# Query and maxima transfers of a decoder layer's routed attention, issued by ScalarE or by SyncE

### What is the reference?

```python
q = heads(Wq, bq); k = heads(Wk, bk); v = heads(Wv, bv)      # 16 heads of 16
q_norm = q / jnp.linalg.norm(q, axis=-1, keepdims=True)
q_scaled = (q_norm + query_embedding[None]) * jax.nn.softplus(temperature)[None]
attn = jnp.einsum('bhqd,bhkd->bhqk', q_scaled, k) / math.sqrt(hd)
attn = jax.nn.softmax(attn, axis=-1)
h = jnp.einsum('bhqk,bhkd->bhqd', attn, v)
...
out = h * masked_gates.sum(axis=-1, keepdims=True)           # gates from softmax(h @ Wr.T + br), top 3
return out @ Wp.T + bp
```

### Which lines change?

In ScalarE's list the four `stack_q` steps of batch 1 follow the copy `fqT:1:0` that fills `fq_high`, ahead of `m_exp:0:6`; they leave SyncE's list. All `m_turn` transfers, of both batches, leave SyncE's list and are issued by ScalarE at the end of its own `m_turn` step, after a wait for the copy's end. Batch 0's `stack_q` and all `stack_k` stay with SyncE. The helper `stack` takes the engine as an argument. TensorE's, VectorE's and GpSimd's lists are unchanged.

```diff
@@ ORDER["scalar"]
-        m_exp:0:2 m_exp:0:3 squares:1:0 m_turn:0:3 fk:1:0 m_exp:0:4 m_exp:0:5 m_values:0:1 fqT:1:0 m_exp:0:6
-        m_values:0:2 m_exp:0:7 m_turn:1:0 m_values:0:3 m_turn:1:1 m_exp:1:0 m_exp:1:1 m_turn:1:2 hT:0:0 m_values:1:0
...
+        m_exp:0:2 m_exp:0:3 squares:1:0 m_turn:0:3 fk:1:0 m_exp:0:4 m_exp:0:5 m_values:0:1 fqT:1:0 stack_q:1:0
+        stack_q:1:1 stack_q:1:2 stack_q:1:3 m_exp:0:6 m_values:0:2 m_exp:0:7 m_turn:1:0 m_values:0:3 m_turn:1:1
...
@@ ORDER["sync"]
-        stack_q:0:3 stack_k:0:3 m_turn:0:0 m_turn:0:1 m_turn:0:2 m_turn:0:3 stack_k:1:0 stack_k:1:1 stack_k:1:2
-        stack_q:1:0 stack_q:1:1 stack_q:1:2 stack_k:1:3 m_turn:1:0 stack_q:1:3 m_turn:1:1 m_turn:1:2 m_turn:1:3
-        norm3:0:0 norm3:1:0
...
+        pack:1:3 z2:0:0 stack_k:0:0 stack_q:0:0 stack_q:0:1 stack_k:0:1 stack_k:0:2 stack_q:0:2 stack_q:0:3 stack_k:0:3 stack_k:1:0 stack_k:1:1 stack_k:1:2 stack_k:1:3 norm3:0:0 norm3:1:0
@@
+        def stack(engine, dst, high, low, low_row, i, done, low_done):
+
+            for j in [*(j for j in range(PARTS) if j != low_row), low_row]:
+                if j == low_row:
+                    engine.wait_ge(*low_done)
+                part = low if j == low_row else high
+                engine.dma_start(dst[j:P:PARTS + 1, 2 * i:2 * i + 2, :].bitcast(F32),
+                                 part[2 * D3 * i:2 * D3 * (i + 1), :, :].bitcast(F32)).then_inc(done, 16)
@@ SyncE
-                    elif name == "m_turn":
-
-                        sp.wait_ge(m_row_done, b * QUADS + i + 1)
-                        sp.dma_start(fq_parts[b][P // 2 - 1:P:P // 2, 2 * i:2 * i + 2, :].bitcast(F32)
-                                     .rearrange("e k (t n) -> e (k t) n", t=T),
-                                     m_row[:, i % 2, :].bitcast(F32)).then_inc(m_stacked[i], 16)
@@ ScalarE
                         nc.scalar.activation(m_row[:, i % 2, :], ring.bank(*step)[0:8, 0:P], ACT.Copy)\
                             .then_inc(m_row_done, 1)
+                        act.wait_ge(m_row_done, n + 1)
+                        act.dma_start(fq_parts[b][P // 2 - 1:P:P // 2, 2 * i:2 * i + 2, :].bitcast(F32)
+                                      .rearrange("e k (t n) -> e (k t) n", t=T),
+                                      m_row[:, i % 2, :].bitcast(F32)).then_inc(m_stacked[i], 16)
+                    elif name == "stack_q":
+
+                        act.wait_ge(parts_set, b + 1)
+                        act.wait_ge(fq_high_done, b + 1)
+                        stack(act, fq_parts[b], fq_high, fq_low, 2, i, q_stacked[i], (fq_low_done, b + 1))
```

More of the change, by code:

```diff
@@ L134 @@
         m_turn:0:0 cross_scores:1:0 cross_turn:1:0 m_exp:0:0 m_exp:0:1 m_turn:0:1 m_values:0:0 m_turn:0:2 x2T:1:0
-        m_exp:0:2 m_exp:0:3 squares:1:0 m_turn:0:3 fk:1:0 m_exp:0:4 m_exp:0:5 m_values:0:1 fqT:1:0 m_exp:0:6
-        m_values:0:2 m_exp:0:7 m_turn:1:0 m_values:0:3 m_turn:1:1 m_exp:1:0 m_exp:1:1 m_turn:1:2 hT:0:0 m_values:1:0
-        m_exp:1:2 m_exp:1:3 m_turn:1:3 m_exp:1:4 m_exp:1:5 m_values:1:1 gate_exp:0:0 m_exp:1:6 m_exp:1:7
-        m_values:1:2 m_values:1:3 hT:1:0 gate_exp:1:0
+        m_exp:0:2 m_exp:0:3 squares:1:0 m_turn:0:3 fk:1:0 m_exp:0:4 m_exp:0:5 m_values:0:1 fqT:1:0 stack_q:1:0
+        stack_q:1:1 stack_q:1:2 stack_q:1:3 m_exp:0:6 m_values:0:2 m_exp:0:7 m_turn:1:0 m_values:0:3 m_turn:1:1
+        m_exp:1:0 m_exp:1:1 m_turn:1:2 hT:0:0 m_values:1:0 m_exp:1:2 m_exp:1:3 m_turn:1:3 m_exp:1:4 m_exp:1:5
+        m_values:1:1 gate_exp:0:0 m_exp:1:6 m_exp:1:7 m_values:1:2 m_values:1:3 hT:1:0 gate_exp:1:0
     """,
@@ L146 @@
     "sync": """
-        load:0:0 xT:0:0 pack:0:0 pack:0:1 load:0:1 pack:0:2 load:0:2 load:0:3 pack:0:3 pack:1:0 pack:1:1 load:0:4
-        pack:1:2 cT:0:0 pack:1:3 z2:0:0 stack_k:0:0 stack_q:0:0 stack_q:0:1 stack_k:0:1 stack_k:0:2 stack_q:0:2
-        stack_q:0:3 stack_k:0:3 m_turn:0:0 m_turn:0:1 m_turn:0:2 m_turn:0:3 stack_k:1:0 stack_k:1:1 stack_k:1:2
-        stack_q:1:0 stack_q:1:1 stack_q:1:2 stack_k:1:3 m_turn:1:0 stack_q:1:3 m_turn:1:1 m_turn:1:2 m_turn:1:3
-        norm3:0:0 norm3:1:0
+        load:0:0 xT:0:0 pack:0:0 pack:0:1 load:0:1 pack:0:2 load:0:2 load:0:3 pack:0:3 pack:1:0 pack:1:1 load:0:4 pack:1:2 cT:0:0
+        pack:1:3 z2:0:0 stack_k:0:0 stack_q:0:0 stack_q:0:1 stack_k:0:1 stack_k:0:2 stack_q:0:2 stack_q:0:3 stack_k:0:3 stack_k:1:0 stack_k:1:1 stack_k:1:2 stack_k:1:3 norm3:0:0 norm3:1:0
     """,
@@ L413, in _ @@
                         sp.dma_start(ident[:, :], identity).then_inc(ident_loaded, 16)
[L415 to L422, removed]
                 for name, b, i in order["sync"]:
@@ L471, in _ @@
                         sp.wait_ge(fk_high_done, b + 1)
-                        stack(fk_parts[b], fk_high, fk_low, 1, i, k_stacked[i], (fk_low_done, b + 1))
+                        stack(sp, fk_parts[b], fk_high, fk_low, 1, i, k_stacked[i], (fk_low_done, b + 1))
                     elif name == "stack_q":
@@ L476, in _ @@
                         sp.wait_ge(fq_high_done, b + 1)
-                        stack(fq_parts[b], fq_high, fq_low, 2, i, q_stacked[i], (fq_low_done, b + 1))
-                    elif name == "m_turn":
-                        sp.wait_ge(m_row_done, b * QUADS + i + 1)
-                        sp.dma_start(fq_parts[b][P // 2 - 1:P:P // 2, 2 * i:2 * i + 2, :].bitcast(F32)
-                                     .rearrange("e k (t n) -> e (k t) n", t=T),
-                                     m_row[:, i % 2, :].bitcast(F32)).then_inc(m_stacked[i], 16)
+                        stack(sp, fq_parts[b], fq_high, fq_low, 2, i, q_stacked[i], (fq_low_done, b + 1))
                     elif name == "norm3":
```

### What did one profiled run look like?

One profiled execution on the slowest core, in us unless ns is written; L12 is line 12 of the kernel. 1 busy time (PEld: TensorE's weight loads), 2 busy tenths in 40 slices (PEclk: granted clock), 3 DMA queues, 4 the chain that ended last, 5 costly groups with the idle time before them and its releaser, 6 DMA issues.

```text
span 192.0 us, 3907 instructions; the slowest of 8 cores (186.9 to 192.0 us)
## 1 busy us (share of the span) xinstructions
PE 169.2 (88%) x1256; PEld 125.5 (65%) x1256; DVE 129.3 (67%) x397; ACT 100.9 (53%) x289; POOL 67.1 (35%) x108
## 2 busy tenths in 40 slices
PE   7839969499999799999999999889899678798897
PEld 2539856268788678988677989667486344554562
DVE  0349999534978955694588587678948589416572
ACT  4236419909759799024888662223567412666200
POOL 8106367903805666264373690300320100000101
PEclk9999999969999999999999999999999999969999
DMA  5999647993050180043510011334001433000101
GB/s 135 258 292 276 193 98 154 303 331 104 0 109 5 37 129 6 2 87 76 108 59 0 3 32 38 86 81 98 2 4 46 101 89 83 15 3 3 39 15 55
DMA packets 17043, 17.09 MB, mean 89 GB/s; under 512 B 1856, under 2 KB 16256, under 8 KB 17024
## 3 DMA queue, kind: packets, MB, share of 16 engines
q1 hardware_dynamic: 17024, 16.85, 35.0%
HBM read 8.95 MB, written 0.52 MB: 49 GB/s over the span
## 4 chain that ended last, share of the span: by engine, by line
PE 43%; DVE 14%; SPq 13%; DMA 11%; ACT 8%; issue 8%; POOL 3%; ACTq 0%; DVEq 0%
SPq L421 10%; DMA v<-in_w_qkv 4%; PE y_bank L682 4%; PE bank L654 4%; PE bank L666 4%; PE bank L621 4%; DMA qk_t<-qk_rot 4%; PE y_bank L607 4%; POOL qk_rot L515 3%; DVE wqkv_low L1070 3%; PE bank L801 3%; DVE rope_sin L1131 2%; PE bank L565 2%; PE bank L736 2%; PE bank L593 2%
## 5 line engine op out<-in xcount | busy, mean ns | idle before, releaser
L523 POOL TENSOR_SCALAR probs<-probs,row_inv 128x128 f32<-128x128 f32 x64 | 26.4, 432 | 27.4 <-DVE row_inv L1152 27.4
L887 ACT ACTIVATE probs<-scores,neg_max 128x128 f32<-128x128 f32 x64 | 28.3, 450 | 6.6 <-DVE neg_max L1143 6.1
L515 POOL TENSOR_TENSOR qk_rot<-qk_rot,rope_sin 128x512 f32<-128x512 f32 x16 | 21.7, 1367 | 22.8 <-DVE rope_sin L1131 22.8
L1143 DVE CUSTOM_DVE_ANT_0 scores<-bank,mask_s 128x128 f32<-128x128 f32 x64 | 19.4, 352 | 9.7 <-ACT probs L887 6.2
L1161 DVE TENSOR_REDUCE m_max<-bank 128x2 f32<-128x512 f32 x32 | 20.0, 683 | 5.0 <-PE bank L769 5.0
L989 ACT ACTIVATE m_probs<-bank 128x512 f32<-128x512 f32 x32 | 16.6, 602 | 8.4 <-PE bank L801 4.4
L607 PE MATMUL y_bank<-warm_tile 128*128 128x512 bf16 x64 | 17.6, 417 | 1.3 <-POOL warm_tile L500 1.3
L494 POOL TENSOR_SCALAR var_eps<-moments 128x2 f32<-128x2 f32 x6 | 1.3, 222 | 44.5 <-DVE moments L1028 44.5
L621 PE MATMUL bank<-x_t_high,wqkv_high 128*128 128x256 f32 x64 | 13.5, 292 | 3.2 <-DVE rope_sin L1131 2.5
L899 ACT ACTIVATE probs_t<-bank 128x384 f32<-128x384 f32 x32 | 13.6, 488 | 4.9 <-PE bank L654 4.9
L654 PE MATMUL bank<-ident,probs 128*128 128x128 f32 x96 | 14.8, 286 | 0.7 <-POOL probs L523 0.5
(11 more groups left out here) (192 smaller groups left out, 386.1 us busy)
## 6 DMA issues: line engine op xcount, KB each, us to landing
qk_t<-qk_rot SPq DMA_DIRECT2D x32, 128.0 KB, 2.4
wqkv_high<-wqkv_low SPq DMA_DIRECT2D x24, 64.0 KB, 2.1
v<-in_w_qkv SPq DMA_DIRECT2D x2, 512.0 KB, 9.2
m_probs<-in_w_out SPq DMA_DIRECT2D x1, 1024.0 KB, 9.0
cross_ws<-in_cross_w SPq DMA_DIRECT2D x1, 768.0 KB, 8.3
x_kept<-in_routed_w SPq DMA_DIRECT2D x1, 768.0 KB, 10.4
fk_parts<-wqkv_low SPq DMA_DIRECT2D x12, 64.0 KB, 2.1
fq_parts<-wqkv_low SPq DMA_DIRECT2D x12, 64.0 KB, 2.1
```

Source lines behind the costliest of these rows:

```text
L515: nc.gpsimd.tensor_tensor(tile, tile, rope_sin[n % 2][:, :], ALU.add).then_inc(rot_done, 1)
L523: ins = nc.gpsimd.tensor_scalar(tile, tile, row_inv[:, n % STAT_SLOTS, t:t + 1], 1.0, ALU.mult, ALU.mult)
L887: ins = nc.scalar.activation(probs[:, n % P_SLOTS, lo:hi], scores[:, n % S_SLOTS, lo:hi], ACT.Exp, bias=neg_max[:, at, t:t + 1], scale=-1. ...
L1143: ins = nc.vector.tensor_tensor_reduce(out=scores[:, n % S_SLOTS, lo:hi], in0=ring.bank("scores", b, h)[:, lo:hi], in1=mask_s[:, lo:hi], s ...
```

### How long did it take before?

| what | us |
|---|---|
| time, median of 3 runs (lowest to highest) | 196.46 (195.76 to 203.89) |
| profiled execution, span of its slowest core, from the first to the last instruction | 192.0 |
| spans of the 8 cores in that execution | 186.9 to 192.0 |
| TensorE, matmuls busy | 169.2 (88%) |
| VectorE busy | 129.3 (67%) |
| ScalarE busy | 100.9 (53%) |
| GpSimd busy | 67.1 (35%) |
| in the chain that ended last, SyncE's stacking transfers (line 421) | 10% of the span |

### What was predicted before the run?

Batch 1's routed attention was taken to wait for SyncE's issues, and after the change for VectorE's maxima and ScalarE. 7 - 1 + 1 = 7, less half a microsecond of slack, about +6.5 us: 203.0 us, range 199.5 to 206.0.

### What happened to the run time?

New time over old: 1.0505, so slower.

The changed kernel takes 206.0 us (median of 4 runs, 205.8 to 207.0) where the kernel before takes 196.1 beside it: a ratio of 1.0505, 95% interval 1.0456 to 1.0555, which is 9.9 us slower. 203.0 was forecast.

A forecast was written before the change was run, and what follows sets the result against it.

The forecast's parts named there:

- an issue holds ScalarE as it holds SyncE: ScalarE behind batch 1's query copy: twelve issues of 0.7, 8.4 us, so exponentials from 151.45 start after 159.4.
- query transfers issued earlier gain next to nothing: Batch 1's scores: first four banks no earlier, last query transfer issued near 159.5 instead of 162.6, gain at most 3 us.
- the one pair that was forecast: Batch 1's pair of scores that waits last, at 164.22 after an idle 0.89 us on a transfer; only it would gain.
- Those scores move to about 162, 7 us later: TensorE, batch 1's first scores (154.94 before): behind the transpose of sums, whose row-sum copy would end near 160.9.
- The four maxima transfers of each batch ... about 1 us: ScalarE, both batches: 0.5 us per maxima transfer, part of it on the chain, a cost of about 1 us.
- half a microsecond of slack: Taken off the summed loss of 7 us, for slack the prediction did not see; no place in the kernel named.
- Gives back about 1 us: Behind batch 1's first scores: catching up on vanished waits for transfers, a gain of about 1 us.
- The strongest case for the other side: ScalarE passes issues on without being held, exponentials keep their place, the 0.89 wait goes: about 195 us; no separate chance given.

### Why the prediction had the direction and the mechanism, and too small a sum

The main cause of the loss: twelve query transfers, issued one after another by ScalarE, keep it for 8.29 us from the exponentials and the copy of row sums that TensorE's list needs next, and TensorE stands 7.34 us ahead of the transposes of the sums; before, it waited 0.32 there. With these transfers alone on ScalarE the kernel took 1.0388 of the time before; with no transfer moved, and ScalarE held as long by 13 useless copies, 1.0387. With 6 copies it was 1.0136. The whole change took 1.0505.

- **That an issue holds ScalarE as it holds SyncE** was right. Twelve issues were forecast at 8.4 us and took 8.29, and the exponentials began 0.10 us behind the last. The Trainium skill says of such transfers (Perfetto Trace Analysis, section "DMA Instruction — HWDGE (DVE, Sync)") that the issuing sequencer is free for its next instruction only when the descriptors have been generated. The trace agrees: 8.47 us of idle time in front of the exponentials are put down to issue.
- **That query transfers issued earlier gain next to nothing** was right, though more scores waited for a transfer than the one pair that was forecast: three groups on core 6, 2.0 us in all. The first transfer cannot start before the copy that fills its source, and the place of the longest of these waits (0.94 us) now waits 1.08 for the copy of row sums. The Trainium skill (DMA: Bandwidth & Descriptors, section "Issuing engines are not separate DMA queues") says that issuing from several engines saves only the sequencer's time for issuing. The trace agrees: the key transfers that SyncE kept land after a median 2.1 us, as all of them did before, and what SyncE saved ScalarE paid.
- **"Those scores move to about 162, 7 us later"**, said of batch 1's first scores, was short by 1.2. Measured from the copy of the query's high part, which stands in front of the moved transfers, they come 8.2 us later (12.7 against 4.5, median of the cores). On core 6 the delay of the row sums makes 7.5: they began 2.57 us after that copy before, 10.05 after. The rest is the clock. From the end of the copy of sums to the first scores it took 1.55 us before and 2.37 after, because transposes and warm products (products of no use that keep TensorE busy) ran at the lower of TensorE's two levels (1.2 GHz, 0.50 granted from 163.0 to 165.7) behind the idle time: four warm products took 1.03 before, 1.92 after. The prediction had no term for that.
- **"The four maxima transfers of each batch ... about 1 us"**, with half a microsecond of slack taken off, was the step that failed most: the term measured 3.4 us. Putting these transfers back on SyncE, with the query transfers left on ScalarE, gave a ratio of 1.0388 in place of 1.0505, and in the profiles 3.4 us: 0.5 ahead of the query copy, where the last maxima transfer of batch 0 stands in front of the copy of the key, and 2.8 behind the first scores. There each copy of maxima is followed by a wait for its end and an issue of 0.5 us before ScalarE gets to the row sums or exponentials that TensorE waits for. Alone on ScalarE, the maxima transfers made the kernel slower by 1.5% (0.7 to 2.3%), in the profiles by 1.6 us. No run shows the slack.
- **"Gives back about 1 us"**, said of the waits for transfers that vanish, came out in size by luck: with the query transfers alone, the stretch from the first scores to the layer's last products was 1.2 us shorter than before (26.2 against 27.4). But it was as short with the copies (26.4 and 26.3), where the query transfers were still SyncE's. The clock makes the better part of it. From 3 us behind the first scores on, the granted clock fell on five cores of the kernel before, and they took 27.4 to 27.8 us; its other three took 26.0 to 27.2. With the query transfers alone it fell on one core (27.2), and the seven others took 26.1 to 26.4; with the copies it fell on none. With the whole change nothing came back: 29.0.

In the sum of the profiles the query transfers make 6.9 us (8.1 up to the first scores, 1.2 given back), where 6 were forecast, and the maxima transfers on top of them 3.4, where half a microsecond was left with the slack taken off: 10.3, and 9.9 in the times, against 6.5. The strongest case for the other side, that ScalarE is not held by its issues, is refuted by the 8.47 us.

Beside the query transfers, the maxima transfers cost more than alone (3.4 against 1.6 us in the profiles; the times cannot tell the two apart), and the rows show two reasons. Alone, they also left SyncE's queue free for the last query transfers: the pair of scores that waited last for one, 0.23 to 0.97 us on six cores before, then waited 0.37 us on two cores and not at all on six. Beside the query transfers no such wait was left to save. And behind the first scores the clock fell on five cores with the maxima transfers alone, as many as before, but on seven with both, against one with the query transfers alone. Where it stayed up, that stretch took 27.3 us with the maxima transfers alone (three cores) and 28.0 with both (one core).

What stays open is how much of the loss the clock makes as a whole. With TensorE kept busy by 6.2 us of extra products in its wait the kernel was no faster (1.0585, interval 1.0501 to 1.0668). On the two cores where the clock then stayed up throughout, 8.6 and 8.1 us were still lost behind the query copy, where the whole change lost 9.8; 1.1 and 0.6 of these are issues of ScalarE that took longer in that kernel. So the clock is the smaller part, and its exact share is not shown.

### What carries over to other kernels?

To relieve a queue that is full of issues, look for an engine that has nothing due in that stretch. ScalarE's share of busy time (53% before) did not say so here; the next instruction in its list, and who waits for it, did. Before moving issues behind the copy that fills their source, count issue time times transfers, and look for the step behind it that another engine's list needs next. Moving the twelve query issues three steps further down ScalarE's list took off only a part of the loss (1.0353 in place of 1.0505): the 7.3 us wait was gone, but TensorE then waited 2.15 us for the later transfers and 2.13 for the next row sums, behind the same hold.

### What did the runs show of the hardware?

- The issue and the running activation of ScalarE overlap: with the query transfers placed behind the exponentials, the first issue started with the last exponentials and not behind them, core 0 of that kernel:

```profile
152.25 0.71 ACTq L400 DMA_DIRECT2D wqkv_high<-wqkv_low  x1
152.28 1.08 ACT L989 ACTIVATE m_probs<-bank 128x512 f32<-128x512 f32 x2
```

- While SyncE was issuing too, ScalarE's first three issues in the changed kernel took 0.72, 0.79 and 0.66 us (core 6); the other nine, as SyncE ended, 0.61 to 0.63. The first transfer that ScalarE issued at all, of one row of maxima, took 1.12 us, the later ones 0.50 to 0.55.
- With TensorE running 6.2 us of warm products meanwhile, the same twelve issues took 8.59 to 9.58 us on the eight cores, against 8.13 to 8.31 without. On core 6 of that kernel one issue of the twelve took 1.92 us; why is not shown.
- The granted clock fell to the lower level behind an idle time of 2.72 us (with 6 copies; 0.50 granted from 155 to 160, core 4) as behind one of 7.34 (the changed kernel; 0.58 from 160 to 170). Behind 6.2 us of products without a gap and then 1.6 to 2.6 us of idle time it fell ahead of the first scores on three cores (idle 1.92, 2.06 and 2.27) and stayed up on five (1.60 to 2.58), so the length of the idle time did not decide it there.
